# Two-layer AdaLN kernel: residual rows spread through a scratch by transfers, gate rows on GpSimd, a reordered prologue, and one barrier per stage end

## The chip, the cores and the metric

One program runs on one core of a Trainium2 chip. The metric is the device time of one execution in microseconds; of the kernel before there are three timed runs and one profiled execution. Every engine (TensorE = PE, VectorE = DVE, ScalarE = ACT, GpSimd = POOL, SyncE = SP) takes its own instructions strictly in the order in which the program lists them, and semaphores tie them together. All data transfers are issued from SP.

## The reference, cut to what matters

Two transformer layers with adaptive modulation run over x of 4 batches x 512 tokens x 256 features. Ahead of both, each layer l turns a small condition c (4 x 256) into six rows of 256 per batch:

```python
mod = silu(c) @ wmod[l]                 # 4 x 1536: shift, scale, gate, shift, scale, gate
h   = layernorm(x) * (1 + scale) + shift
x   = x + gate * attention(h)           # layer 0: decayed linear attention, 32 heads of 64
...                                     # then the feed-forward part, then layer 1
```

The shift and scale rows are needed at once, feature by feature (tile `modT`). The gate rows, clipped and partly multiplied by three outer rows (`out_gamma`, `out_beta`, `bo`), are needed on all 128 partitions and only where a residual is added: the first use is in the last pair of heads of the decay attention. They live in `BR`, 128 partitions x 6 rows x 4 batches x 256.

## The kernel before, in words

The program is a list of stages, each opened by `run(...)`. A stage consists of phases; each phase appends its piece to every engine's instruction list, so the order of the phases in `run` is the order on each engine. At the end of a stage every engine drains, a barrier follows, and then each phase gives its semaphores back: `sems` (L89) registers `give_back`, which clears the phase's semaphores on POOL and runs a barrier of all engines. The first stage (the prologue) has eight phases with semaphores, the middle stage two, the last stage three; four more sets are given back at the very end of the program.

Prologue, in the order of its phases: `statistics` and `load_inputs` (transfers of c, x, both modulation weights, the constants), `normalise` (per-token mean and rstd on POOL; ACT writes the normalised rows `acc`, all four batches one after the other, L332), `modulation` 0 (PE L220: c times wmod, 4 x 1536 in three pieces; ACT L177 copies each piece to `m_rows`; PE L229 transposes four rows; DVE L184 and L187 make `modT`), `to_features` (PE L357 transposes `acc`; ACT L368 and DVE L382 apply scale and shift; DVE L386 casts to the high part `hTh`; the low part `hTl` is the difference, batches 0 and 2 on POOL L396, 1 and 3 on DVE L378), `modulation` 1, `residual_rows`, `first_loads0` (the transfers of the first pair of heads' weights).

`residual_rows` runs the function `gates` of both layers on DVE (L192 to L209, rows of 4 x 256), splits the six rows in a high and a low part (L249, L251), and spreads them: twelve times PE multiplies a selector by the two parts (L277) and ACT copies 128 x 512 from PSUM to `BR` (L266).

The second stage is `decay_attention`: 16 pairs of heads x 4 batches. Its first work is `stage(0)`: ACT casts the landed weights to `a_w_hi` (L616, L617), POOL makes `a_w_lo` (L720), then PE projects (L103 to L105). SP loads the two large `wqk` tensors of layer 1 (L461, 2 MB each) at once, and then in a loop the next pair's weights, which ACT picks up in step 2 of the running pair.

Of the kernel before, what the change touches and what calls it, by code (L numbers as in the profile page):

```python
# [152 lines left out]
def modulation(nc, g, ctx, block, l):  # L153
# [34 lines left out]

    def gates(dve):

        for j, k in enumerate((2, 5)):
            dve.tensor_scalar(sn[:, j, :], m4[:, k * D:(k + 1) * D], 0.0, 2.0, ALU.is_ge, ALU.mult).then_inc(s_sn, 1)  # L192
            dve.tensor_scalar(ng[:, j, :], m4[:, k * D:(k + 1) * D], -1.0, 0.25, ALU.mult, ALU.max).then_inc(s_ng, 1)
# [38 lines left out]


def residual_rows(nc, g, ctx, block):

    def sb(n, s, d=F32):
        return ctx.enter_context(nc.sbuf_tensor("r_" + n, s, d))
    R4 = g["R4"]
    Rh = sb("rows_hi", [B, 6, D], F32R)
    Rl = sb("rows_lo", [B, 6, D], F32R)  # L240
    sel = sb("selectors", [B, B * P], F32R)
    ps = g["modulation_ps"]
    s_sel, s_hi, s_lo, s_bc, s_copied = sems(nc, ctx, *["r_" + n for n in "sel hi lo spread copied".split()])

    @block.vector
    def _(dve):
        def split(pair):
            r = slice(2 * pair, 2 * pair + 2)
            dve.tensor_copy(Rh[:, r], R4[:, r]).then_inc(s_hi, 1)  # L249
            dve.wait_ge(s_hi, pair + 1)  # L250
            dve.tensor_tensor(Rl[:, r], R4[:, r], Rh[:, r].bitcast(F32), ALU.subtract).then_inc(s_lo, 1)  # L251

        dve.tensor_copy(sel[:], g["const"][0:B, CE:CE + B * P]).then_inc(s_sel, 1)
        for l, (gates, s_rows) in enumerate(g["gates"]):
            dve.wait_ge(s_rows, 3)
            gates(dve)
            dve.wait_ge(g["s_R"][l], 2)

            for pair in ((0,), (1, 2))[l]:
                split(pair)  # L260

    @block.scalar
    def _(act):
        for i in range(12):
            act.wait_ge(s_bc, i + 1)
            act.copy(g["BR"][:, 2 * (i // 4):2 * (i // 4) + 2, i % 4, :],  # L266
                     ps[:, i % 2, :].rearrange("p (a n) -> p a n", a=2)).then_inc(s_copied, 1)

    @block.tensor
    def _(pe):  # L270
        pe.wait_ge(s_sel, 1)
        for i in range(12):
            pe.wait_ge(s_lo, i // 4 + 1)
            reach(pe, s_copied, i - 1)
            b = i % 4
            for k, R in enumerate((Rh, Rl)):
                mm = pe.matmul(ps[:, i % 2, :], sel[:, b * P:(b + 1) * P],  # L277
                               R[:, 2 * (i // 4):2 * (i // 4) + 2, :].rearrange("p a n -> p (a n)"),
                               start=k == 0, stop=k == 1)
            mm.then_inc(s_bc, 1)  # L280
# [21 lines left out]
def normalise(nc, g, ctx, block, tag):  # L302
# [23 lines left out]

    @block.scalar
    def _(act):
        for b in range(B):
            act.wait_ge(s_nm, b + 1)  # L330
            for t in range(b * T, b * T + T):
                act.activation(xn[:, t, :], x[:, t, :], ACT.Identity, bias=nm[:, t:t + 1],  # L332
                               scale=rs[:, t:t + 1]).then_inc(s_xn, 1)
# [2315 lines left out]
```

## Time and profile before

| what | value |
|---|---|
| median of 3 runs | 1716.25 us (1716.15 to 1719.06) |
| profiled execution, its time | 1718.17 us |
| profiled execution, span from first to last instruction | 1716.4 us |
| PE busy | 1609.8 us (94%) |
| POOL busy | 747.9 us (44%) |
| prologue, from the start to the first matmul of the decay stage | 67.03 us |
| last ACT copy of the prologue ends | 59.60 us |

Times inside the profile count from the span's start. The span covers the instructions alone; the execution's own time is 1.8 us longer. A busy PE is not a PE at its peak, and its clock has two levels, 1.2 and 2.4 GHz, shown as a granted clock of 0.50 and 1.00.

### The profile page before, as it was taken

How to read it: one execution, taken by the hardware profiler on the slowest of the kernel's cores; microseconds unless marked ns; L12 is line 12 of the kernel's file. 1: busy time of each engine (PE TensorE's matmuls, PEld its weight loads, DVE VectorE, ACT ScalarE, POOL GpSimd, SP SyncE). 2: the span in 40 equal slices, each digit the busy share in tenths (PEclk: the TensorE clock that was granted, in tenths of full speed). 3: DMA queues.
4: the chain of work that ended last, by engine and by line, in shares of the span. 5: the costliest groups of instructions: out<-in, count | busy, mean ns of one | idle time of the engine just before them, and what ended most of it. 6: DMA issues, size and time to landing. Idle time of an engine off the chain costs nothing. (4 is left out here: it accounts for less than half of the span.)

```text
span 1716.4 us, 37539 instructions
## 1 busy us (share of the span) xinstructions
PE 1609.8 (94%) x12930; PEld 1390.4 (81%) x12930; DVE 1121.5 (65%) x2922; ACT 754.3 (44%) x1639; POOL 747.9 (44%) x719
## 2 busy tenths in 40 slices
PE   5699999999999999996778999999999999999896
PEld 2599999999999999984457888888888888887686
DVE  4466666666666666666664777777767777767886
ACT  3344444444444444424344454444444445444764
POOL 2255555555555555563353332222232222235465
PEclk8699999999999999998989999999999999999998
DMA  4200000000000000010101121212121212110001
GB/s 164 116 19 21 20 20 21 20 20 21 21 20 20 20 20 20 3 46 25 33 1 45 39 61 38 61 29 60 29 60 29 65 30 60 29 33 21 1 13 38
DMA packets 39308, 60.59 MB, mean 35 GB/s; under 512 B 5512, under 2 KB 27820, under 8 KB 38960
## 3 DMA queue, kind: packets, MB, share of 16 engines
q1 hardware_dynamic: 39216, 59.54, 11.8%
q8 instruction: 37, 0.61, 0.1%
q14 instruction: 55, 0.45, 0.1%
HBM read 40.64 MB, written 2.10 MB: 25 GB/s over the span
## 5 line engine op out<-in xcount | busy, mean ns | idle before, releaser
L2052 POOL TENSOR_TENSOR hTf<-c_v_raw,c_bv 128x512 f32<-128x512 f32 x64 | 81.1, 1267 | 442.3 <-ACT c_v_raw L1853 442.3
L1872 ACT ACTIVATE c_probs<-c_masked_scores,c_minus_max_scaled,rrms 128x256 f32<-128x256 f32 x256 | 151.1, 591 | 108.3 <-DVE c_minus_max_scaled L1996 108.1
L103 PE MATMUL a_ps<-a_w_hi,hTh 128*128 128x256 f32 x512 | 150.0, 293 | 8.1 <-POOL a_w_lo L720 8.1
L105 PE MATMUL a_ps<-a_w_hi,hTl 128*128 128x256 f32 x512 | 143.2, 280 | 0.0
L104 PE MATMUL a_ps<-a_w_lo,hTh 128*128 128x256 f32 x512 | 143.1, 280 | 0.0
L645 DVE TENSOR_TENSOR a_k<-a_ps,a_sig_kv 128x512 f32<-128x512 f32 x64 | 44.3, 692 | 149.1 <-ACT a_sig_kv L599 149.1
L599 ACT ACTIVATE a_sig_kv<-a_ps 128x512 f32<-128x512 f32 x128 | 76.6, 598 | 132.2 <-PE a_ps L105 132.2
L1792 PE MATMUL c_ps<-c_probsT,hTf 128*128 128x128 f32 x1024 | 125.2, 275 | 2.2 <-DVE c_probsT L2013 1.8
L1753 PE MATMUL c_ps<-c_kT_wrapped,c_qT 128*64 128x256 f32 x1024 | 124.6, 385 | 0.0
L1981 DVE TENSOR_TENSOR c_attnT_lo<-c_ps,c_attnT_hi 128x512 fp32r<-128x512 f32 x64 | 44.3, 692 | 120.8 <-ACT c_attnT_hi L1890 120.8
L1792 PEld LDWEIGHTS c_ps<-c_probsT,hTf 128*128 128x128 f32 x1024 | 119.5, 191 | 2.9 <-DVE c_probsT L2013 2.2
L737 POOL TENSOR_TENSOR a_y_lo<-hTf,a_y_hi 128x512 fp32r<-128x512 f32 x64 | 83.2, 1300 | 79.7 <-ACT a_y_hi L629 79.6
L1946 DVE SCALAR_TENSOR_TENSOR acc<-c_ps,c_row_sum_recip,acc 128x256 f32<-128x256 f32 x256 | 111.9, 479 | 7.8 <-PE c_ps L105 1.1
L748 POOL TENSOR_TENSOR a_qT_decayed<-hTf,a_decays 128x512 f32<-128x512 f32 x64 | 81.7, 1276 | 80.8 <-DVE hTf L653 80.8
L660 DVE TENSOR_TENSOR hTf<-a_ps,masks 128x512 f32<-128x512 f32 x128 | 82.5, 687 | 50.6 <-PE a_ps L524 50.6
L103 PEld LDWEIGHTS a_ps<-a_w_hi,hTh 128*128 128x128 f32 x512 | 97.2, 190 | 16.4 <-POOL a_w_lo L720 8.8
L743 POOL TENSOR_TENSOR a_k_decayed<-a_k,a_decays 128x512 f32<-128x512 f32 x64 | 66.7, 1042 | 88.0 <-DVE a_k L645 79.2
L1992 DVE CUSTOM_DVE_ANT_0 c_masked_scores<-c_ps,const 128x256 f32<-128x256 f32 x256 | 99.6, 420 | 3.7 <-issue 3.7
L105 PE MATMUL a_ps<-hTh,a_w_lo 128*128 128x512 f32 x256 | 101.0, 395 | 0.0
L103 PE MATMUL a_ps<-hTh,a_w_hi 128*128 128x512 f32 x256 | 100.5, 393 | 0.0
L104 PE MATMUL a_ps<-hTl,a_w_hi 128*128 128x512 f32 x256 | 100.1, 391 | 0.0
L606 ACT ACTIVATE a_gate<-a_ps 128x512 f32<-128x512 f32 x64 | 38.2, 597 | 136.5 <-PE a_ps L105 136.5
(384 smaller groups left out, 5135.6 us busy)
## 6 DMA issues: line engine op xcount, KB each, us to landing
hTf<-hTf SPq DMA_DIRECT2D x96, 128.0 KB, 2.3
w_landing<-in_w SPq DMA_DIRECT2D x16, 512.0 KB, 3.2
then_keys_norm_and_first<-in_w SPq DMA_DIRECT2D x16, 384.0 KB, 3.6
then_keys_norm_and_first<-in_wqk SPq DMA_DIRECT2D x2, 2056.0 KB, 10.5
hTf<-hTf SPq DMA_DIRECT2D x64, 64.0 KB, 2.1
BR<-in_wmod SPq DMA_DIRECT2D x2, 1536.0 KB, 9.9
then_keys_norm_and_first<-in_w_ffn SPq DMA_DIRECT2D x16, 192.0 KB, 2.5
wo_landing<-in_wo SPq DMA_DIRECT2D x16, 128.5 KB, 2.1
```

Of the source, the lines that this page charges most:

```text
L103: pe.matmul(out, lh, rh, start=start, stop=False)
L104: pe.matmul(out, lh, rl, start=False, stop=False)
L105: return pe.matmul(out, ll, rh, start=False, stop=stop)
L660: ins = dve.tensor_tensor(s[:].rearrange("p (c i) -> p c i", c=T), ps[:, bsc + i, :].rearrange("p (c i) -> p c i", c=T), bcast(mk[:, i * P ...
L737: pool.tensor_tensor(yl[:], y, yh[:].bitcast(F32), ALU.subtract).then_inc(s_yl, 1)
L748: pool.tensor_tensor(qs[:, b % 2, :].rearrange("p (c i) -> p c i", c=T), q.rearrange("p (c i) -> p c i", c=T), bcast(dec[:, 0:P], 1, T), A ...
L1753: mm = pe.matmul(score_tile(t)[r:r + HALF], qT[:, n:n + HALF], kx[:, n:n + KEYS], start=True, stop=True)
L1792: mm = pe.matmul(out[:, tiles, q], values[:, b % 2, j, r * P:(r + 1) * P], pT[:, slots, q], start=j == 0 and values is v, stop=j == T - 1, ...
L1872: act.activation(pr[:, t, :], Sm[:, t, :], ACT.Exp, bias=nmq[:, t:t + 1], scale=rr[:, 2, b * T + t:b * T + t + 1], accum_out=den[:, r, t:t ...
L1946: ins = dve.scalar_tensor_tensor(d, ps[:, bo + t // 2, (t % 2) * D:(t % 2 + 1) * D], rd[:, r, t:t + 1], d, ALU.mult, ALU.add)
L1992: dve.tensor_tensor_reduce(Sm[:, t, :], score_tile(t), cn[:, CM:CM + KEYS], 1.0, MASKED, ALU.add, ALU.min, nmx[:, t:t + 1]).then_inc(s_min, 1)
L2052: pool.tensor_tensor(v[:, b % 2, 2 * r:2 * r + 2], v0[:], bcast(bv[:], 1, 2), ALU.add).then_inc(s_v, 1)
```

## The change

Five things are done.

1. `residual_rows` is removed. The gate rows go to three small tiles in the first partitions of `shared` (the `wqk` tile). In the decay stage SP stores them to a scratch in HBM, waits for the three stores, and loads each batch's six rows back to all 128 partitions of `BR`; only then does it load `wqk`, over the rows' place.
2. `gates` leaves DVE: POOL computes them inside each `modulation`, except the two absolute-value rows, which stay on DVE. The fused operation of DVE becomes two on POOL: ten POOL operations of 4 x 256 for layer 0, nine for layer 1.
3. ACT normalises only batch 0 first; batches 1 and 2 come between the copies of `modulation` 0, and batch 3 after the first operation of `to_features`.
4. The first pair's weights are cast and split in the prologue (`first_loads0`, now ahead of `modulation` 1), and not in `stage(0)`. The zeroing of `sqacc` on POOL moves behind the first decays.
5. Each stage ends with one barrier for all its semaphore sets, and the whole program with one more.

```diff
 def sems(nc, ctx, *names):
-    def give_back():
-        nc.clear_and_free_semaphores(got)
-        nc.all_engine_barrier()
-    ctx.callback(give_back)
+    ctx.callback(nc.clear_and_free_semaphores, got)
 def modulation(nc, g, ctx, block, l):
     @block.scalar
             act.copy(m4[:, n * 512:(n + 1) * 512], ps[0:B, bank_of[n], :]).then_inc(s_rows, 1)
+            if l == 0 and n > 0:
+                g["rows_of_batch"](act, n)
...
+    @block.gpsimd
+    def _(pool):
+        pool.wait_ge(s_rows, 3)
+        for j, k in enumerate((2, 5)):
+            pool.tensor_scalar(sn[:, j, :], m4[:, k * D:(k + 1) * D], 0.0, 2.0, ALU.is_ge, ALU.mult).then_inc(s_sn, 1)
+            pool.tensor_scalar(ng[:, j, :], m4[:, k * D:(k + 1) * D], -1.0, 0.25, ALU.mult, ALU.max).then_inc(s_ng, 1)
+        pool.wait_ge(s_sn, 2)
+        for j in range(2):
+            pool.tensor_scalar(sn[:, j, :], sn[:, j, :], 1.0, None, ALU.subtract).then_inc(s_sn, 1)
+        pool.wait_ge(s_sn, 4)
+        pool.wait_ge(s_ab, 2)
...
+        for j in range(2):
+            pool.tensor_tensor(dst[j], sn[:, j, :], ab[:, j, :], ALU.mult).then_inc(s_gb, 1)
...
-def residual_rows(nc, g, ctx, block):
...
 def to_features(nc, g, ctx, block, tag, shift, slots=2):
+            if b == 0:
+                g["rows_of_batch"](act, 3)
 def decay_attention(nc, g, ctx, block):
     @block.sync
+        for i, rows in enumerate(g["R4"]):
+            sp.dma_start(g["rows"][:, 2 * i:2 * i + 2, :], rows).then_inc(s_kept, 16)
+        sp.wait_ge(s_kept, 48)
+        for b in range(B):
+            sp.dma_start(g["BR"][:, :, b, :], g["rows"][b].partition_broadcast(P)).then_inc(s_spread, 16)
...
+        decays(0, 0, 0)
         pool.memset(sqacc[:], 0.0).then_inc(s_zsq, 1)
         pool.wait_ge(s_zsq, 1)
-        stage(0)
-        decays(0, 0, 0)
 def first_loads0(nc, g, ctx, block):
+    @block.scalar
+        act.wait_ge(s_lw, 16)
+        act.copy(wh[:, 512:1024], land[:, 512:1024]).then_inc(s_whi, 1)
+        act.copy(wh[:, 0:512], land[:, 0:512]).then_inc(s_whi, 1)
+    @block.gpsimd
+        for i, c in enumerate((slice(512, 1024), slice(0, 512))):
+            pool.wait_ge(s_whi, i + 1)
+            pool.tensor_tensor(wl[:, c], land[:, c], wh[:, c].bitcast(F32), ALU.subtract).then_inc(s_w, 1)
 def build(nc, args, out):
+        ctx.callback(nc.all_engine_barrier)
         def run(*phases):
             with ExitStack() as stack:
+                stack.callback(nc.all_engine_barrier)
             run((statistics, "n0_"), (load_inputs,), (normalise, "n0_"), (modulation, 0), (to_features, "n0_", 0),
-                (modulation, 1), (residual_rows,), (first_loads0,))
+                (first_loads0,), (modulation, 1))
```

On POOL this stood from the low parts of `to_features` on: the end of the prologue with its eight clears (the rows marked ISA, each followed by a barrier), then the decay stage's first work.

```order
-L396 TENSOR_TENSOR hTl<-hTf,hTh 128x2x512 x2
-L2527 UNCONDITIONAL_BRANCH
-L94 ISA x8
-L714 UNCONDITIONAL_BRANCH
-L774 MEMSET sqacc 128x2048
-L720 TENSOR_TENSOR a_w_lo<-w_landing,a_w_hi 128x512 x2
-L743 TENSOR_TENSOR a_k_decayed<-a_k,a_decays 128x512
```

In the change the same stretch of POOL reads so; `wqk_then_keys_norm_and_first` is the tile `shared`, and the layer-0 gates (the same ten operations, with `m_abs`) stand ahead of its first row.

```order
+L355 TENSOR_TENSOR hTl<-hTf,hTh 128x2x512 x2
+L768 UNCONDITIONAL_BRANCH
+L773 TENSOR_TENSOR a_w_lo<-w_landing,a_w_hi 128x512 x2
+L190 UNCONDITIONAL_BRANCH
+L195 TENSOR_SCALAR m_sign<-m_rows 4x256
+L196 TENSOR_SCALAR m_neg<-m_rows 4x256
+L195 TENSOR_SCALAR m_sign<-m_rows 4x256
+L196 TENSOR_SCALAR m_neg<-m_rows 4x256
+L199 TENSOR_SCALAR m_sign<-m_sign 4x256 x2
+L206 TENSOR_TENSOR wqk_then_keys_norm_and_first<-m_sign,sqacc 4x256 x2
+L213 TENSOR_TENSOR wqk_then_keys_norm_and_first<-wqk_then_keys_norm_and_first,i_outer_rows 4x256
+L2510 UNCONDITIONAL_BRANCH
```

What moved: the two `a_w_lo` operations now stand inside the prologue, and the nine gate operations of layer 1 are the last work of POOL ahead of the stage's end.

On ACT, in the prologue, this stood between the first normalised rows and the casts of the weights.

```order
-L332 ACTIVATE acc<-x,n_minus_mean_rstd,n_rstd 128x256 x16
-L173 UNCONDITIONAL_BRANCH
-L177 COPY m_rows<-m_ps 4x512 x3
-L361 UNCONDITIONAL_BRANCH
-L368 ACTIVATE hTf<-n_t_ps,modT 128x512 x4
-L173 UNCONDITIONAL_BRANCH
-L177 COPY m_rows<-m_ps 4x512 x3
-L262 UNCONDITIONAL_BRANCH
-L266 COPY BR<-m_ps 128x2x256 x12
```

In the change the rows of batches 1 to 3 come later, and the twelve copies to `BR` are gone.

```order
+L173 COPY m_rows<-m_ps 4x512 x2
+L284 ACTIVATE acc<-x,n_minus_mean_rstd,n_rstd 128x256 x4
+L173 COPY m_rows<-m_ps 4x512
+L284 ACTIVATE acc<-x,n_minus_mean_rstd,n_rstd 128x256 x4
+L318 UNCONDITIONAL_BRANCH
+L325 ACTIVATE hTf<-n_t_ps,modT 128x512
+L284 ACTIVATE acc<-x,n_minus_mean_rstd,n_rstd 128x256 x4
+L325 ACTIVATE hTf<-n_t_ps,modT 128x512 x3
+L762 UNCONDITIONAL_BRANCH
+L765 CAST a_w_hi<-w_landing 128x512
+L766 CAST a_w_hi<-w_landing 128x512
```

What moved: the third copy of `m_rows`, which stood behind 16 operations, now stands behind 8.

On SP, at the start of the decay stage, the change puts seven transfers ahead of the two of `wqk` and of the loop that loads the second pair's weights.

```order
+L405 UNCONDITIONAL_BRANCH
+L419 DMA residual_rows<-wqk_then_keys_norm_and_first 4x512 x3
+L422 DMA BR<-residual_rows 128x6x256 x4
+L424 DMA wqk_then_keys_norm_and_first<-in_wqk 128x4112 x2
+L425 UNCONDITIONAL_BRANCH
+L425 ISA
+L411 ISA
+L411 DMA w_landing<-in_w 128x1024
```

What moved: `w_landing` of the second pair is issued behind 3.15 MB of `BR` besides the 4.2 MB of `wqk` that stood ahead of it before.

## Rows read from the trace of the kernel before

**Rows 1.** The page: PE's granted clock in 40 slices.

```profile
PEclk8699999999999999998989999999999999999998
```

**Rows 2.** Timeline, prologue: start us, us, engine, line, out<-in, count [idle before <-releaser].

```profile
9.09 6.28 PE L220 MATMUL m_ps<-BR,i_silu 128*4 128x512 f32 x8 [9.09 <-DMA BR<-in_wmod]
...
16.60 6.13 ACT L332 ACTIVATE acc<-x,n_minus_mean_rstd,n_rstd 128x256 f32<-128x256 f32 x12 [5.42 <-POOL n_minus_mean_rstd L325]
...
20.39 0.23 POOL L325 TENSOR_SCALAR n_minus_mean_rstd<-n_mean_rstd 128x4 f32<-128x4 f32 x1
22.64 1.04 ACT L177 COPY m_rows<-m_ps 4x512 f32<-4x512 f32 x2
...
26.86 0.58 ACT L177 COPY m_rows<-m_ps 4x512 f32<-4x512 f32 x1 [3.19 <-PE m_ps L220]
...
28.54 0.19 DVE L184 COPY modT<-m_ps 128x32 f32<-128x32 f32 x1 [10.60 <-PE m_ps L229]
...
30.52 0.81 DVE L382 TENSOR_SCALAR hTf<-n_t_ps,modT 128x512 f32<-128x512 f32 x1 [1.51 <-PE n_t_ps L357]
31.43 0.69 DVE L386 CAST hTh<-hTf 128x1024 fp32r<-128x1024 f32 x1
32.21 2.36 POOL L396 TENSOR_TENSOR hTl<-hTf,hTh 128x1024 fp32r<-128x1024 f32 x1 [11.58 <-DVE hTh L386]
32.95 2.17 DVE L386 CAST hTh<-hTf 128x1024 fp32r<-128x1024 f32 x1
33.99 5.31 PE L220 MATMUL m_ps<-BR,i_silu 128*4 128x512 f32 x12
40.56 1.23 DVE L378 TENSOR_TENSOR hTl<-hTf,hTh 128x1024 fp32r<-128x1024 f32 x1
...
59.01 0.59 ACT L266 COPY BR<-m_ps 128x512 f32<-128x512 f32 x1 [0.27 <-PE m_ps L277]
```

**Rows 3.** Timeline, first 10 us of the decay stage.

```profile
63.83 1.80 POOL L774 MEMSET sqacc<- 128x2048 f32 x1 [23.86 <-POOLq L95]
...
64.76 3.47 DVE L701 MEMSET acc<- 128x4096 f32 x1 [12.71 <-PEq L95]
...
67.03 0.58 PE L103 MATMUL a_ps<-a_w_hi,hTh 128*128 128x256 f32 x1 [8.06 <-POOL a_w_lo L720]
...
73.30 0.69 DVE L645 TENSOR_TENSOR a_k<-a_ps,a_sig_kv 128x512 f32<-128x512 f32 x1 [4.66 <-ACT a_sig_kv L599]
```

**Rows 4.** Groups by line and shape: shapes, count | busy us, mean ns | idle before.

```profile
L731 POOL TENSOR_TENSOR a_wo_lo<-a_wo_scaled,a_wo_hi 128x256 fp32r<-128x256 f32 x16 | 11.7, 734 | 2.3
...
L727 POOL TENSOR_TENSOR a_wo_scaled<-wo_landing 128x256 f32<-128x256 f32 x16 | 9.8, 615 | 47.9 <-PE a_ps L105 47.9
```

**Rows 5.** L94 on POOL, prologue's end: ns min/median/max, first and last start.

```profile
L94 POOLq DRAIN  x8: 58/71/208, 59.8 to 63.2; - x8
L94 POOLq EVENT_SEMAPHORE_RANGE_CLEAR  x8: 45/64/94, 59.9 to 63.5; - x8
```

**Rows 6.** L94 on POOL at the program's end, same columns.

```profile
L94 POOLq DRAIN  x7: 60/70/86, 1713.3 to 1715.9; - x7
```

**Rows 7.** Timeline of ACT: it takes the second pair's weights.

```profile
106.67 0.63 ACT L616 CAST a_w_hi<-w_landing 128x512 fp32r<-128x512 f32 x1
```

**Rows 8.** Transfers: KB each, median us from issue to landing.

```profile
then_keys_norm_and_first<-in_w SPq DMA_DIRECT2D x16, 384.0 KB, 3.6
then_keys_norm_and_first<-in_wqk SPq DMA_DIRECT2D x2, 2056.0 KB, 10.5
...
then_keys_norm_and_first<-in_rows SPq DMA_DIRECT2D x16, 128.0 KB, 3.9
```

**Rows 9.** Windows of 1 us: busy time by engine, granted clock, DMA share, GB/s.

```profile
14.00:15.00 1.00, 1.00 (x3) 0.13 (x1) 0.97 (x7) 0.00 (x0) 0.30 (x2) 1.00 1.15 375
37.00:38.00 1.00, 1.00 (x4) 0.25 (x3) 1.00 (x2) 0.38 (x1) 1.00 (x1) 1.00 0.00 0
72.00:73.00 1.00, 1.00 (x6) 0.91 (x6) 0.00 (x0) 0.44 (x1) 0.00 (x0) 0.72 1.00 428
```

More of the change, by code:

```diff
@@ L187, in _ @@
             dve.tensor_scalar(c[:, j:j + 2, :], c[:, j:j + 2, :], 1.0, None, ALU.add).then_inc(s_modT, 1)
[L189 to L193, printed above, removed]
         dve.wait_ge(s_ng, 2)
@@ L231, in _ @@
         mm.then_inc(s_tr, 1)
-def residual_rows(nc, g, ctx, block):
[L236 to L280, printed above, removed]
 def statistics(nc, g, ctx, block, tag):
@@ L325, in _, with rows_of_batch @@
             pool.tensor_scalar(nm[:, t], mr[:, t], -1.0, None, ALU.mult).then_inc(s_nm, 1)
+    def rows_of_batch(act, b):
+        act.wait_ge(s_nm, b + 1)
+        for t in range(b * T, b * T + T):
+            act.activation(xn[:, t, :], x[:, t, :], ACT.Identity, bias=nm[:, t:t + 1],
+                           scale=rs[:, t:t + 1]).then_inc(s_xn, 1)
+    g["rows_of_batch"] = rows_of_batch
     @block.scalar
     def _(act):
[L329 to L333, printed above, removed]
+        rows_of_batch(act, 0)
 def to_features(nc, g, ctx, block, tag, shift, slots=2):
@@ L411, in decay_attention @@
     land, oland, mk = g["first0"]
-    sb("w_lead", [P, 8])
-    wh = sb("w_hi", [P, 1024], F32R)
-    wl = sb("w_lo", [P, 1024], F32R)
+    wh, wl = g["a_w"]
     dec = sb("decays", [P, P + 2])
@@ L440, in decay_attention @@
             "wo_hi_done k_decayed_done q_decayed_done "
-            "sq_summed squares_total mean_done gained").split()])
+            "sq_summed squares_total mean_done gained rows_kept rows_spread").split()])
+    s_w, s_whi = g["s_a_w"]
     N = HP
@@ L615, in stage @@
             reach(act, s_pg, 4 * h)
-            act.copy(wh[:, 512:1024], land[:, 512:1024]).then_inc(s_whi, 1)
-            act.copy(wh[:, 0:512], land[:, 0:512]).then_inc(s_whi, 1)
+            if not (isinstance(h, int) and h == 0):
+                act.copy(wh[:, 512:1024], land[:, 512:1024]).then_inc(s_whi, 1)
+                act.copy(wh[:, 0:512], land[:, 0:512]).then_inc(s_whi, 1)
             reach(act, s_qs, 4 * h)
@@ L785, in first_loads0 @@
     land, oland, mk = g["first0"]
-    a, (s_l,) = g["args"], sems(nc, ctx, "first0_landed")
+    a, (s_l, s_lw) = g["args"], sems(nc, ctx, "first0_landed", "first0_w_landed")
+    wh, wl = g["a_w"]
+    s_w, s_whi = g["s_a_w"]
     @block.sync
     def _(sp):
-        sp.dma_start(land[:, 0:1024], a["w0"][0]).then_inc(s_l, 16)
+        sp.dma_start(land[:, 0:1024], a["w0"][0]).then_inc(s_lw, 16)
         sp.dma_start(land[:, 1024:1024 + P + 2], a["dec0"][0]).then_inc(s_l, 16)
@@ L793, in _ @@
         sp.dma_start(mk[:], a["mask0"][0]).then_inc(s_l, 16)
-        sp.wait_ge(s_l, 64)
+        sp.wait_ge(s_l, 48)
+    @block.scalar
+    def _(act):
+        act.wait_ge(s_lw, 16)
+        act.copy(wh[:, 512:1024], land[:, 512:1024]).then_inc(s_whi, 1)
+        act.copy(wh[:, 0:512], land[:, 0:512]).then_inc(s_whi, 1)
+    @block.gpsimd
+    def _(pool):
+        pool.wait_ge(s_lw, 16)
+        for i, c in enumerate((slice(512, 1024), slice(0, 512))):
+            pool.wait_ge(s_whi, i + 1)
+            pool.tensor_tensor(wl[:, c], land[:, c], wh[:, c].bitcast(F32), ALU.subtract).then_inc(s_w, 1)
 def residual_features(nc, g, ctx, block):
@@ L2502, in build @@
     with ExitStack() as ctx:
+        ctx.callback(nc.all_engine_barrier)
         def sb(n, s, d=F32):
             return ctx.enter_context(nc.sbuf_tensor(n, s, d))
-        g = {"args": args, "out": out, "const": sb("const", [P, CW]), "x": sb("x", [P, NT, D]),
+        g = {"args": args, "out": out, "rows": nc.dram_tensor("residual_rows", (B, 6, D), F32, kind="Internal").ap(),
+             "const": sb("const", [P, CW]), "x": sb("x", [P, NT, D]),
              "modT": sb("modT", [P, 16, B]), "BR": sb("BR", [P, 6, B, D]), "mhalf": sb("mhalf", [P, NT]),
@@ L2538, in build @@
                 ("masks0", 2 * P + 1))]
-            g["R4"] = g["sqacc"][0:B, 0:6 * D].rearrange("p (r d) -> p r d", r=6)
+            attention0.enter_context(nc.sbuf_tensor("a_w_lead", [P, 8], F32))
+            g["a_w"] = [attention0.enter_context(nc.sbuf_tensor("a_w_" + n, [P, 1024], F32R)) for n in ("hi", "lo")]
+            g["R4"] = [shared[0:B, 2 * i * D:2 * (i + 1) * D].rearrange("p (r d) -> p r d", r=2) for i in range(3)]
             run((statistics, "n0_"), (load_inputs,), (normalise, "n0_"), (modulation, 0), (to_features, "n0_", 0),
-                (modulation, 1), (residual_rows,), (first_loads0,))
+                (first_loads0,), (modulation, 1))
             run((decay_attention,))
```

27 lines of the change are left out of this document (13 added, 14 removed).

## The prediction

> **What bounds the kernel now.** I read the page first. PE's granted clock is at its full level in nearly every slice except the first two [rows 1]: the steady stages are bound by PE, and the change touches none of their instructions. So I went to where PE does not run: the first 67 us, and the stage ends.
>
> The timeline of the prologue shows three parts. (a) Until 42.2 us, work that the decay stage needs: PE's first modulation product from 9.09, the normalised rows on ACT from 16.60 to 22.73, the third copy of the modulation rows at 26.86, `modT` at 28.54, and then the features, whose last low part ends on DVE at 41.79 [rows 2]. A chain, mostly waiting: ACT's copies of pieces 0 and 1 start at 22.64 though PE had them at 15.37, because 16 row operations stand ahead of them in ACT's order. (b) From 42.2 to 59.60, only the gate rows and their spread, ending with ACT's twelfth copy at 59.01 + 0.59 [rows 2]. Nothing in the decay stage needs these before its last pair of heads. (c) From 59.60 to the first matmul at 67.03: 4.23 us of drain, eight clears and eight barriers until POOL's first work at 63.83, then 3.2 us in which the weights are cast and split, which PE waits for (8.06 us idle, released by `a_w_lo`) [rows 3]. All of (b), most of (c) and a part of (a) are what the change can win.
>
> **The change part by part.** I follow the new prologue on each engine, with the old start of batch data kept, since its transfers are the same.
>
> *ACT and PE.* The row operations take 6.13 / 12 = 0.51 us each, so a batch 2.05 us [rows 2]. Batch 1 still starts at 16.60 and ends at 18.65. Piece 2 of the modulation: eight passes took 6.28 us, 0.79 each, so four end near 18.5; its copy of 0.58 us runs from 18.65 to 19.23, where it ended at 27.44 before. That is 8.2 us earlier. `modT` starts near 20.3 instead of 28.54.
>
> *POOL, layer 0 gates.* POOL is free at 20.39 + 0.23 = 20.6. No row shows its scalar operation on 4 x 256. From below it is 0.23 us (128 x 4 on POOL [rows 2]); from above 0.73 us, the slower two-input operation on 128 x 256 [rows 4]. I take 0.5 us, between, as one input is read and not two, and for the two-input ones 0.7 us (rows: 0.615 and 0.734). Ten operations: 6 x 0.5 + 4 x 0.7 = 5.8, with waits between them 6.3 us, so 27 us. DVE needs the second `m_neg` for its two absolute values: four operations after 20.6, at 22.7, and is through with them at about 23.5.
>
> *DVE.* Its first feature operation was at 30.52, the last low part ended at 41.79: 11.27 us [rows 2]. It starts now at about 23.5 and ends near 35. It is not the last any more. ACT's rows of batch 3, 2.05 us, stand ahead of ACT's second feature operation, which then comes at 24.2; DVE reaches its second cast only at about 25, so I cost them at nothing (without that cover, at most 1 us).
>
> *POOL again.* Low parts of batches 0 and 2: 2.36 us and, as then, about 3.3, thus 27 + 5.7 = 32.7. Then `a_w_lo`, two operations of 1.27, 35.2 us; their weights landed by 21 us and ACT's casts (two of 0.63 us [rows 7] behind its last feature operation near 29.5) are ready. Then the nine gate operations of layer 1: 6 x 0.5 + 3 x 0.7 + waits = 5.6 us. They also need PE's second product, twelve passes behind the last transposes, near 28.3. Before, they took 5.31 us, 0.44 each, and the window 37 to 38 us shows the full level [rows 2, 9]; then the last copy ends near 34.5 and POOL is the last. At the lower level, 0.79 each, they would end at 37.7 and the gates at 43.9. I take the end of the prologue at 42.3, one third of the way from 40.8 (35.2 + 5.6) to 43.9, with half a microsecond for POOL operations that DVE holds up.
>
> *A rule against the change.* When DVE's cast ran beside POOL's low part, it took 2.17 us instead of 0.69, ending half a microsecond after POOL's [rows 2]; so gates on POOL can hold DVE up and be held up. The Trainium skill, SBUF — State Buffer, section Who interferes with whom, says that DVE's two-port modes and GpSimd exclude each other for a whole instruction. By that rule, the trace agrees. The rival below prices it from the rows.
>
> *Stage end.* Seven periods of drain, clear and barrier took 63.2 - 59.8 = 3.4 us, 0.486 each, of which 0.071 + 0.064 = 0.135 are drain and clear [rows 5]: a barrier costs 0.35 us. Seven of them go and one clear (seven phases are left): the gap of 4.23 becomes 1.65 us.
>
> *Weights already staged.* PE needs nothing more after the barrier: the 3.2 us from 63.83 to 67.03 [rows 3] become 0.1. First matmul: 42.3 + 1.65 + 0.1 = 44.05, against 67.03: **23.0 us**. DVE's clearing of `acc`, 3.47 us from 0.93 after the stage's start, and the 0.38 of the states behind it, end 4.8 us after it; the first `a_k` comes 73.30 - 67.03 = 6.3 after the first matmul: hidden still, with 1.6 us to spare. POOL's 1.80 us for `sqacc` now stands behind the first decays, where POOL (44% busy) has room; uncovered it would cost 1.8. PE starts at the lower level in both kernels after an idle stretch; the window 72 to 73 shows it rising [rows 9]. If it kept the full level across the shorter gap, up to half of 5.2 us would be won, 2.6.
>
> *Other ends.* The middle stage loses one barrier, 0.35. At the end seven periods ran from 1713.3, six of them in 2.6 us, 0.43 each [rows 6], so a barrier is 0.30 there; five go, one clear (of `a_w`) is added: 1.5 - 0.135 = 1.4 us. The other stages had one barrier and keep it.
>
> *Transfers.* SP stores three pieces and waits; with three issues and at most 3.6 us to land [rows 8] the loads of `BR` start some 4.5 us into the stage. Before the second pair's weights are then 3.15 + 4.2 + 0.5 = 7.9 MB. At the 428 GB/s of the window 72 to 73, in which `wqk` was moving, that is 18.4 us, 25 us into the stage with landing. ACT takes these weights 106.67 - 67.03 = 39.6 us after the first matmul [rows 3, 7]. Cost nothing; cover 15 us. The pieces of `BR` are 1 KB like the rows of x, which moved at 375 GB/s [rows 9]. `BR` is used hundreds of microseconds later. The Trainium skill, DMA: Bandwidth & Descriptors, section Why a DMA increments its semaphore by 16 and not by 1, lets the slowest dimension set the number of engines, here 128 copies, so all 16; no row shows this for so large a spread.
>
> **Sum.** 23.0 + 0.35 + 1.4 = 24.7 us. The profiled execution took 1718.17 us, which gives 1693.5; the median of the runs is 1.9 us lower, 1716.25, which gives **1691.5 us**.
>
> **The rivals.**
> - *POOL becomes the bound and is held up.* All 19 gate operations at 0.73, and each of DVE's four casts and two low parts, as in the pair at 32.95, costs POOL or DVE half a microsecond: 19 x 0.73 = 13.9 instead of 9.9, plus 2 to 3. The prologue ends at about 49 with everything against it, 46.5 with half. Gain 20.5, time 1695.7. For it: that cast, stretched threefold. Against: 4-partition rows may be quicker, and DVE is through when layer 1's gates run. Chance 0.18.
> - *The second pair's weights come late* (the side on which it ends slower). The spread reads one 6 KB source 128 times. The nearest row is `in_rows`, 128 KB spread from 1 KB: 3.9 us, where 384 KB of `in_w` issued just ahead took 3.6 [rows 8]. Were all of the 3.9 its rate, it would be 34 GB/s, and 3.15 MB would take 93 us: a stall of near 70 us in ACT, behind which the high parts of the outputs and then PE wait. It stalls from below 135 GB/s (23 us left for the spread after 4.5 and 12 for the rest), and outweighs the 24.7 us from below 66 GB/s. Against it: three times the bytes landed in less time, so most of the 3.9 cannot be rate. Partial stall 0.05, time about 1703; slower 0.04, time about 1725.
> - *More is won*: gate operations near 0.3 us, no hold-ups, PE at full level at the stage's start. End at 40, plus 1 for the clock: gain 28, time 1688. Chance 0.08.
> - *The early part does not do what it says*: some wait keeps ACT's third copy late, the 8 us stay, only the spread, the barriers and the staging are won. Gain 17, time 1699. For it, nothing in the rows except that data of batch 2 arrives near 18.6; chance 0.04.
>
> **How the numbers follow.** The forecast (gain of 22 to 27) has 0.61. The range runs from 1687, a little past the case where more is won, to 1699, the end of POOL's rival and the kept 8 us; outside are the stalls and some part of the tails, under 2 in 10. A difference of 0.2% (3.4 us) is what a measurement can tell. Faster by more: 0.95. Within: 0.01. Slower: 0.04, all of it the transfer's rival.
>
> **What would show it.** First matmul of the decay stage at 42 to 47 us; last work of the prologue on POOL, layer 1's gate operations; the third copy of the modulation rows near 19; one barrier behind seven clears, with 1.5 to 1.9 us from the last work to the first; the second pair's casts on ACT 39 to 40 us after the first matmul, not later; from there to the end the same length as before, less 0.35 and 1.4. The forecast is wrong if POOL's scalar rows take over 0.7 us, if the cast on DVE stretches again and again, or if `w_landing` arrives later than 39 us into the stage.

## The result, and the profile after

The changed kernel takes 1702.47 us (median of 4 runs, 1702.09 to 1702.60), the kernel before 1716.24: a ratio of 0.9915, 95% interval 0.9903 to 0.9927. It is 13.8 us faster, where 24.7 was forecast, and outside the forecast range, whose upper end was 1699. The profiled execution took 1702.56 us with a span of 1699.5, 16.9 us less than before. Of the 3.1 us between 16.9 and 13.8, 1.9 is that the profiled execution of before stood above its median, and 1.3 that 3.06 us lie outside the new span, against 1.77.

The timeline of the new prologue and of the stage's start answers to [rows 2, 3] (start us, us, engine, line, out<-in, count, idle before):

```profile
18.61 0.56 ACT L173 COPY m_rows<-m_ps 4x512 f32<-4x512 f32 x1
...
20.60 1.08 POOL L195 TENSOR_SCALAR m_sign<-m_rows 4x256 f32<-4x256 f32 x1
...
24.86 0.94 DVE L188 TENSOR_TENSOR m_abs<-m_rows,m_neg 4x256 f32<-4x256 f32 x2 [4.45 <-POOL m_neg L196]
...
28.69 4.10 DVE L345 CAST hTh<-hTf 128x1024 fp32r<-128x1024 f32 x1
29.22 0.71 POOL L211 TENSOR_TENSOR then_keys_norm_and_first<-m_neg,i_outer_rows 4x256 f32<-4x256 f32 x1
...
29.90 2.34 POOL L355 TENSOR_TENSOR hTl<-hTf,hTh 128x1024 fp32r<-128x1024 f32 x1
...
34.39 3.26 POOL L355 TENSOR_TENSOR hTl<-hTf,hTh 128x1024 fp32r<-128x1024 f32 x1 [2.15 <-DVE hTh L345]
...
37.61 3.91 POOL L773 TENSOR_TENSOR a_w_lo<-w_landing,a_w_hi 128x512 fp32r<-128x512 f32 x2
38.23 2.17 DVE L337 TENSOR_TENSOR hTl<-hTf,hTh 128x1024 fp32r<-128x1024 f32 x1
...
48.99 0.71 POOL L213 TENSOR_TENSOR then_keys_norm_and_first<-then_keys_norm_and_first,i_outer_rows 4x256 f32<-4x256 f32 x1
51.98 0.96 SPq L419 DMA_DIRECT2D residual_rows<-then_keys_norm_and_first  x3
52.00 0.30 ACT L583 COPY a_decays<-w_landing 128x130 f32<-128x130 f32 x1 [14.71 <-PEq L2508]
52.03 0.55 PE L99 MATMUL a_ps<-a_w_hi,hTh 128*128 128x256 f32 x1 [14.02 <-PEq L2508]
```

Read down POOL. From 20.60 to 49.70 it has one pause that counts, the 2.15 us ahead of its second low part, and the first matmul comes at 52.03: 15.0 us earlier than the 67.03 of [rows 3], where 23.0 were forecast. The groups of POOL from 41 to 50 us, by line and shape (count | busy us, mean ns | idle before), show what it does there:

```profile
L195 POOL TENSOR_SCALAR m_sign<-m_rows 4x256 f32<-4x256 f32 x2 | 2.1, 1071 | 0.0
L196 POOL TENSOR_SCALAR m_neg<-m_rows 4x256 f32<-4x256 f32 x2 | 2.1, 1066 | 0.0
L199 POOL TENSOR_SCALAR m_sign<-m_sign 4x256 f32<-4x256 f32 x2 | 1.7, 866 | 0.0
L206 POOL TENSOR_TENSOR then_keys_norm_and_first<-m_sign,sqacc 4x256 f32<-4x256 f32 x2 | 1.4, 712 | 0.1
L213 POOL TENSOR_TENSOR then_keys_norm_and_first<-then_keys_norm_and_first,i_outer_rows 4x256 f32<-4x256 f32 x1 | 0.7, 712 | 0.1
```

The two-input operation costs the 0.7 us that was taken. The scalar operation costs 1.07 us with two steps and 0.87 with one, where 0.5 was taken and 0.73 was the upper bound.

From the last work to the first, one barrier stands behind seven clears (L2508 on POOL, 45 to 53 us; ns min/median/max, first and last start), where [rows 5] had eight of each:

```profile
L2508 POOLq DRAIN  x8: 40/61/122, 50.0 to 51.7; - x8
L2508 POOLq EVENT_SEMAPHORE_RANGE_CLEAR  x7: 45/64/95, 50.1 to 51.6; - x7
```

From there to the end little differs. The last stage's drain begins at 1697.5, which is 1645.5 us after the first matmul, against 1713.3 - 67.03 = 1646.3 before [rows 3, 6]; behind it stand 2.0 us, against 3.1. So 16.9 = 15.0 + 0.8 + 1.1. Of the 0.8, the barrier that is gone from the middle stage has 0.23 (POOL idles there for 3.28 us, before for 3.51), and 0.75 can be put down to the clock. These two make a little more than the 0.8; the last stage is 0.6 us longer than before, for which no row here shows a cause. Windows of 1 us from the first matmul on, of the changed kernel (the granted clock is the third figure from the end):

```profile
55.03:56.03 1.00, 1.00 (x7) 1.00 (x7) 1.00 (x1) 0.53 (x1) 0.00 (x0) 0.50 0.81 274
56.03:57.03 1.00, 1.00 (x9) 0.96 (x9) 0.73 (x2) 0.10 (x1) 0.00 (x0) 0.98 1.03 339
```

PE stays at its lower level (1.2 GHz, shown as 0.50) for 4.0 us; before, the same windows turn in 72.03 to 73.03 at a mean of 0.74, so after 5.5 us. At half the clock, 1.5 us more cost 0.75.

### The profile page after: what moved, and what is told of

Read it like the earlier page. It is cut to its first block and busy times, and to the rows that moved or that the text cites. A ratio compares the mean times of both kernels' runs of the same rounds, so it can differ in the third digit from the quotient of the medians.

```text
span 1699.5 us, 37332 instructions
## 1 busy us (share of the span) xinstructions
PE 1596.0 (94%) x12906; PEld 1382.8 (81%) x12906; DVE 1117.3 (66%) x2900; ACT 746.7 (44%) x1627; POOL 765.8 (45%) x738
```

## The experiments

In each diff `-` is the changed kernel (or, where said, the kernel before) and `+` the experiment.

**e1: all gates on DVE, in place.** The ten and nine operations go back to DVE with its fused operation, but stay inside each `modulation`.

```diff
-    @block.gpsimd
-    def _(pool):
-            pool.tensor_scalar(sn[:, j, :], m4[:, k * D:(k + 1) * D], 0.0, 2.0, ALU.is_ge, ALU.mult).then_inc(s_sn, 1)
...
-            pool.tensor_scalar(sn[:, j, :], sn[:, j, :], 1.0, None, ALU.subtract).then_inc(s_sn, 1)
...
-            pool.tensor_tensor(dst[j], sn[:, j, :], ab[:, j, :], ALU.mult).then_inc(s_gb, 1)
...
+    @block.vector
+    def _(dve):
+            dve.tensor_scalar(sn[:, j, :], m4[:, k * D:(k + 1) * D], 0.0, 2.0, ALU.is_ge, ALU.mult).then_inc(s_sn, 1)
...
+            dve.scalar_tensor_tensor(dst[j], sn[:, j, :], 1.0, ab[:, j, :], ALU.subtract, ALU.mult).then_inc(s_gb, 1)
```

> The changed kernel with all gate rows back on VectorE, each layer's inside its own modulation, with the old fused operation; everything else is kept. Theory A (the price of GpSimd's scalar operation on 4 x 256, 1.07 and 0.86 us where 0.5 was taken, set the end of the prologue, by its own length and by VectorE waiting for m_neg): layer 0's rows take 3.3 us of VectorE from 20.4 us, the features start at 23.7 instead of 25.7, GpSimd is free for its low parts, layer 1's rows take 3 us behind the second modT. Last work near 40 us instead of 49.7, first matmul near 42 instead of 52.0, time about 1692.5. Theory B (the features and the hold-ups between the two engines' low parts set the end, whoever computes the gates): last work not before 46 us, time not under 1699.

Measured: 1690.99 us (1690.81 to 1692.03, 5 runs), ratio 0.9849 [0.9836, 0.9861]. Its timeline:

```profile
20.67 0.28 DVE L191 TENSOR_SCALAR m_sign<-m_rows 4x256 f32<-4x256 f32 x1
...
23.92 0.79 DVE L341 TENSOR_SCALAR hTf<-n_t_ps,modT 128x512 f32<-128x512 f32 x1
...
30.09 3.26 POOL L355 TENSOR_TENSOR hTl<-hTf,hTh 128x1024 fp32r<-128x1024 f32 x1 [2.15 <-DVE hTh L345]
...
33.32 3.91 POOL L773 TENSOR_TENSOR a_w_lo<-w_landing,a_w_hi 128x512 fp32r<-128x512 f32 x2
33.94 2.17 DVE L337 TENSOR_TENSOR hTl<-hTf,hTh 128x1024 fp32r<-128x1024 f32 x1
...
36.24 1.08 DVE L185 TENSOR_SCALAR modT<-modT 128x8 f32<-128x8 f32 x2
...
39.85 0.41 DVE L209 TENSOR_TENSOR then_keys_norm_and_first<-then_keys_norm_and_first,i_outer_rows 4x256 f32<-4x256 f32 x1
...
42.17 0.55 PE L99 MATMUL a_ps<-a_w_hi,hTh 128*128 128x256 f32 x1 [6.75 <-PEq L2508]
```

The layer-0 gates take 3.3 us on DVE, where POOL took 9.3 (20.60 to 29.93), and the first matmul is at 42.17. From POOL's first low part on, the waits and hold-ups between DVE and POOL are as long as in the changed kernel (2.15, 3.26, 3.91, 2.17), so they are not what separates 42.17 from 52.03. DVE's casts are shorter, above all the second, 2.17 where the changed kernel has 4.10. This version beats both kernels, by 25.3 us against the one before and by 11.5 against the changed one.

**e2: both layers' gates on DVE, behind the second `modT`.**

```diff
+    g.setdefault("gates", []).append(gates)
+    if l:
+        @block.vector
+        def _(dve):
+            for rows in g["gates"]:
+                rows(dve)
```

> The same, but both layers' gate rows stand on VectorE behind the second modT. Theory A: nothing stands ahead of the features, they start near 21.5 us and end near 33; both layers' rows then take 6.3 us from about 35: last work near 41, first matmul near 43.5, time about 1694. Theory B: as for the other placement, not under 1699.

Measured: 1692.67 us (1692.03 to 1693.21, 4 runs), ratio 0.9857 [0.9843, 0.9871]. The first matmul is at 44.11, 1.9 us later than in e1. The features start at 22.18 and the gates run from 35.53 to 42.20. Wherever DVE does the gates, they are cheap.

**e3: both layers' gates on POOL, at its end.** The same, with POOL, and the absolute values on DVE behind the second `modT`.

> The changed kernel with both layers' gate rows on GpSimd behind its last low part and the split of the weights. If only the length of the 19 operations on GpSimd counts (theory A, its first half): GpSimd is free at about 33 us, and 9.2 + 8.2 us of rows end near 50.5, as now: time 1702 to 1704. If VectorE's wait for m_neg and the hold-ups make most of the loss (theory A, its second half), then the time falls to 1697 or less, since both are gone here.

Measured: 1704.86 us (1700.93 to 1706.27), ratio 0.9925 [0.9912, 0.9937], so it is no faster than the changed kernel; the rival, that waits and hold-ups make most of the loss, wanted 1697 or less. Its first matmul is at 55.41. Its timeline of POOL:

```profile
36.02 1.08 POOL L196 TENSOR_SCALAR m_sign<-m_rows 4x256 f32<-4x256 f32 x1
...
44.85 1.07 POOL L196 TENSOR_SCALAR m_sign<-m_rows 4x256 f32<-4x256 f32 x1
...
52.37 0.71 POOL L214 TENSOR_TENSOR then_keys_norm_and_first<-then_keys_norm_and_first,i_outer_rows 4x256 f32<-4x256 f32 x1
```

The 19 operations take 17.1 us in one row (36.02 to 53.08), with DVE waiting beside them, against 9.9 in the sum and 13.9 in the prediction's worst case. This is the price with next to nothing in the way.

**e4: the barriers back.** `give_back` with its barrier after each clear, as before.

```diff
-    ctx.callback(nc.clear_and_free_semaphores, got)
+    def give_back():
+        nc.clear_and_free_semaphores(got)
+        nc.all_engine_barrier()
+    ctx.callback(give_back)
```

> The changed kernel with a barrier behind every semaphore set again. The prediction's price (0.30 to 0.35 us for each barrier over a clear): 6 in the prologue, 1 in the middle, 6 at the end: 4.2 us, time 1706.6. By the changed kernel's own rows (a clear without a barrier takes 0.21 us, 0.135 was taken): 0.275 each in the prologue, 3.3 us in all, time 1705.8. If the barriers overlapped with other waits: under 1 us.

Measured: 1703.55 us (1702.85 to 1704.88), ratio 0.9924 [0.9911, 0.9937]; the first matmul is at 53.73:

```profile
L94 POOLq DRAIN  x7: 54/68/127, 50.1 to 53.2; - x7
```

The last work ended at 49.86, so the gap is 3.87 us against 2.33: six barriers more are 1.54, or 0.26 each and not 0.35. The program's end, from the last stage's drain, takes 3.4 us (1698.0 to 1701.4) instead of 2.0, so the rows give 1.5 + 1.4 us at the two ends. Yet the time differs from the changed kernel's by 1.1 us only, where 3.3 or 4.2 were expected: the stretch between first matmul and last drain was 1.2 us shorter (1644.3), which no edit explains, and the time outside the span was shorter as well (last section). The measurement cannot tell 1.1 us from nothing, nor does it exclude 3.3.

**e5: only layer 1's gates on DVE**, layer 0's on POOL as in the change.

```diff
+    if l == 0:
+        block.gpsimd(gates_pool)
+    else:
+        block.vector(gates)
```

> The changed kernel, but the nine gate operations of layer 1 run on DVE (with the fused operation), those of layer 0 stay on POOL. Theory A (the price of POOL's scalar operation, 1.07 and 0.86 us where 0.5 was taken, is what makes the prologue long): layer 0's part of it stays, layer 1's goes. DVE is free of the low part of batch 3 at 40.4, its layer-1 gates take 3.0 us as in the kernel with all gates on DVE, so they end near 44.5 instead of 49.70; first matmul near 46.9, time 1697.4. So layer 1 has 5.1 us of the 9.9 that moving all the gates won, layer 0 the rest. Rival B (mutual hold-up of DVE and POOL is the cause): layer 1's gates on POOL run while DVE is idle, so moving them wins at most what the operations on DVE are quicker by the lower bound, under 2 us: 1700.5 or more.

Measured: 1697.57 us (1693.07 to 1698.24, 4 runs), ratio 0.9885 [0.9870, 0.9900]; first matmul at 46.55:

```profile
41.62 0.28 DVE L219 TENSOR_SCALAR m_sign<-m_rows 4x256 f32<-4x256 f32 x1
...
44.23 0.41 DVE L237 TENSOR_TENSOR then_keys_norm_and_first<-then_keys_norm_and_first,i_outer_rows 4x256 f32<-4x256 f32 x1
46.51 0.94 SPq L448 DMA_DIRECT2D residual_rows<-then_keys_norm_and_first  x3
```

Layer 1's gates on POOL cost 5.5 us (52.03 to 46.55), in a stretch where DVE does next to nothing, so this is price and no hold-up. Layer 0's are the other 4.4 (46.55 to 42.17).

**e6: the row order back.** ACT writes all four batches' rows first.

```diff
-        rows_of_batch(act, 0)
+        for b in range(B):
+            rows_of_batch(act, b)
```

> The changed kernel, but ACT writes all four batches of normalised rows first, as in the kernel before. If the third copy of the modulation rows heads the whole chain (gates of layer 0, low parts, a_w_lo, gates of layer 1, all on POOL one behind the other), it comes 8.2 us later, at 26.9 instead of 18.61, and the first matmul too: at 60.2, time 1710.7. Rival: POOL's hold-ups and waits hide a part of it, because features and casts are ready earlier relative to POOL: first matmul near 56, time 1706.5. If the row order does nothing: 1702.5.

Measured: 1709.24 us (1706.81 to 1709.94), ratio 0.9957 [0.9943, 0.9970]:

```profile
26.92 0.57 ACT L173 COPY m_rows<-m_ps 4x512 f32<-4x512 f32 x1 [3.19 <-PE m_ps L221]
27.58 1.08 POOL L193 TENSOR_SCALAR m_sign<-m_rows 4x256 f32<-4x256 f32 x1 [6.89 <-ACT m_rows L173]
...
59.01 0.55 PE L99 MATMUL a_ps<-a_w_hi,hTh 128*128 128x256 f32 x1 [14.25 <-PEq L2505]
```

The copy comes 8.3 us later and the first matmul 7.0 us later, where 8.2 were expected. The difference stands in POOL's rows: here its first gate operation waits for the copy and starts at 27.58; in the changed kernel it starts at 20.60, behind POOL's own statistics, while the copy has ended at 19.17. So in the changed kernel the copy has 1.4 us to spare on this path. The new row order is worth half of the whole gain.

**e7: the spread four times**, each waiting for the one before.

```diff
+        for again in range(1, 4):
+            sp.wait_ge(s_spread, 16 * B * again)
+            for b in range(B):
+                sp.dma_start(g["BR"][:, :, b, :], g["rows"][b].partition_broadcast(P)).then_inc(s_spread, 16)
```

> The changed kernel, but the spread of the gate rows is done four times, one after the other, each waiting for the one before; 12.6 MB instead of 3.15 MB stand ahead of wqk and of the second pair's weights. In the changed kernel the transfers were through at 76.3 and ACT took the second pair's weights at 90.94, so cover is about 14 us. Each repetition is expected to take 9 to 11 us (7.3 at 430 GB/s and the landing of the last), 27 to 33 in all: the second pair's weights come 13 to 18 us late, which PE waits for once: time 1716 to 1720, and the stall is seen on ACT at the cast of the second pair. Rival: the spread is cheaper than its bytes (or the waiting is made good later in the stage): below 1706. Other rival: a spread running beside the matmuls slows the engines, then time goes up by more than the stall.

Measured: 1724.53 us (1722.66 to 1725.50), ratio 1.0046 [1.0030, 1.0061]: slower than before. First the loads of the second pair's weights on SP, in the changed kernel and then in e7; then e7's ACT, and its longest wait of PE:

```profile
60.37 0.35 SPq L411 DMA_DIRECT2D w_landing<-in_w  x1
```

```profile
97.08 0.35 SPq L411 DMA_DIRECT2D w_landing<-in_w  x1
...
113.43 0.62 ACT L584 CAST a_w_hi<-w_landing 128x512 fp32r<-128x512 f32 x1 [21.21 <-DMA w_landing<-in_dec]
...
PE a_ps L99 <- POOL a_w_lo L688: 20.8, 1, 20.8
```

Three more spreads delay the load by 36.7 us, 12.2 each where 9 to 11 were expected, and PE stalls 20.8; the time is 22.1 us above the changed kernel's, past the 1716 to 1720 that were expected, and the 1.3 us beside the stall are within what kernels differ by without an edit (last section). From the stall follows the cover, 36.7 - 20.8 = 15.9 us, against the prediction's 15. The mechanism on which the slower side rested is real, and one spread stays well clear of it.

**e8: POOL's prices.** Eight more operations behind `a_w_lo`, timed by themselves.

```diff
+        two, one = (-1.0, 0.25, ALU.mult, ALU.max), (-1.0, None, ALU.mult)
+        for form, p, n in ((two, B, 128), (two, B, 512), (one, B, 128), ((0.0, 2.0, ALU.is_ge, ALU.mult), B, 128),
+                           (two, P, 128), (one, P, 128)):
+            pool.tensor_scalar(q[0:p, o:o + n], land[0:p, 0:n], *form)
+            o += n
+        for p in (B, P):
+            pool.tensor_tensor(q[0:p, o:o + 128], land[0:p, 0:128], land[0:p, 128:256], ALU.mult)
```

> The changed kernel with eight more operations on POOL behind a_w_lo, in which DVE is nearly idle: tensor_scalar with two operations on 4x128, 4x512 and 128x128, with one on 4x128 and 128x128, is_ge and mult on 4x128, and two-input multiplication on 4x128 and 128x128. Only their durations count. If the price hangs on elements per partition (two operations 1.07 us at 256): about 0.6 at 128 and 2.0 at 512, and the same 0.6 on 128 partitions; one operation about 0.5 at 128, two inputs 0.4. If a fixed part makes it: 0.9 to 1.0 at 128 and 1.2 at 512. If few partitions cost more than many: 128x128 under half of 4x128. First matmul about 6 us later than in the changed kernel, 58.

The groups by shape, and the line's durations (min/median/max):

```profile
L778 POOL TENSOR_SCALAR sqacc<-w_landing 4x512 f32<-4x512 f32 x1 | 1.9, 1908 | 0.0
L778 POOL TENSOR_SCALAR sqacc<-w_landing 4x128 f32<-4x128 f32 x3 | 1.8, 601 | 0.0
L778 POOL TENSOR_SCALAR sqacc<-w_landing 128x128 f32<-128x128 f32 x2 | 1.1, 579 | 0.0
...
L781 POOL TENSOR_TENSOR sqacc<-w_landing 4x128 f32<-4x128 f32 x1 | 0.4, 443 | 0.0
L781 POOL TENSOR_TENSOR sqacc<-w_landing 128x128 f32<-128x128 f32 x1 | 0.4, 442 | 0.0
...
L778 POOL TENSOR_SCALAR sqacc<-w_landing x6: 521/638/1908, 41.5 to 45.7; 4x128 f32<-4x128 f32 x3, 128x128 f32<-128x128 f32 x2, 4x512 f32<-4x512 f32 x1
```

The number of partitions does not matter: 442 and 443 ns. The two-step operation takes 638 ns on 128 columns (the median of six; the three at 4x128, two with two steps and one with one, average 601), 1070 on 256 (the changed kernel's gates) and 1908 on 512: about 0.21 us and 3.3 ns a column. The one-step operation: 521 and 866, so 2.7 ns a column. The two-input operation: 443 and 712, so 2.1 ns. On POOL the operation with one tile input is the dearer one, even with a single step.

**e9: the barriers alone.** The kernel before, with the diff's part 5 and nothing else.

```diff
...
-    ctx.callback(give_back)
+    ctx.callback(nc.clear_and_free_semaphores, got)
...
+        ctx.callback(nc.all_engine_barrier)
+                stack.callback(nc.all_engine_barrier)
```

> The kernel before with part 5 of the change alone: one barrier per stage end and one more for the program. By the prediction's prices (0.35 us each of seven in the prologue, 0.35 in the middle, 0.30 each of five at the end): 4.3 us, 0.25% faster. By what putting the barriers back into the changed kernel showed (1.5 us for six in the prologue, 0.26 each, and little at the other ends): 1.8 + 0.26 + 1.0 = 3.1 us, 0.18% faster. If clears wait longer for each other without the barriers between: 1 to 2 us.

Measured: 1712.63 us (1711.72 to 1714.84, 10 runs), ratio 0.9976 [0.9966, 0.9985]. That is 4.2 us, near the 4.3 of the prediction's prices, but the interval reaches from 2.6 to 5.8 us and holds the 3.1 as well. POOL's first work in the stage starts at 60.14, where the last copy ended at 58.10: a gap of 2.04 against 4.23, so seven barriers are 2.19, or 0.31 each.

**e10 and e11: the staging back.** The first pair's weights are cast and split in `stage(0)` again; e10 is the changed kernel with that, e11 is e1 with that.

```diff
 def decay_attention(nc, g, ctx, block):
+        stage(0)
         decays(0, 0, 0)
         pool.memset(sqacc[:], 0.0).then_inc(s_zsq, 1)
 def first_loads0(nc, g, ctx, block):
...
-            pool.tensor_tensor(wl[:, c], land[:, c], wh[:, c].bitcast(F32), ALU.subtract).then_inc(s_w, 1)
```

> The changed kernel with part 4 undone: the first pair's weights are cast and split at the start of the decay stage again, as in the kernel before. Theory A (POOL is the chain of the new prologue, so a_w_lo there costs the chain what it saves behind the barrier): POOL's a_w_lo of 3.91 us leaves the prologue, layer 1's gates start at 37.65, end near 45.9, the stage starts near 48.2, and the first matmul comes 3.2 us later as before, near 51.4 instead of 52.03: time 1701.9, no difference from the changed kernel (1702.5) that can be told. Rival (staging is worth its 3.1 us in full, POOL would wait for the rows of layer 1 anyway): 1705.6.

> The kernel with all gates on DVE (1690.99 us, first matmul 42.17), with the first pair's weights cast and split at the start of the decay stage again. There DVE is the last of the prologue and POOL's a_w_lo lies beside it, only stretching DVE's low part and modT (2.17 instead of 1.23, 1.08 instead of 0.3). Theory A: without it the prologue ends 1.6 us earlier, the first matmul comes 3.2 us after the stage's start: net 1.6 later, 43.8, time 1692.6. Rival (staging fully hidden there): 1694.1. Rival (no worth there either): 1691.

Measured: e10 1700.58 us (1699.26 to 1701.52), ratio 0.9905 [0.9890, 0.9920]; e11 1691.47 us (1690.96 to 1692.76), ratio 0.9851 [0.9838, 0.9865]. Of e10:

```profile
45.84 0.71 POOL L213 TENSOR_TENSOR then_keys_norm_and_first<-then_keys_norm_and_first,i_outer_rows 4x256 f32<-4x256 f32 x1
48.94 1.11 SPq L419 DMA_DIRECT2D residual_rows<-then_keys_norm_and_first  x3
...
49.65 2.50 POOL L683 TENSOR_TENSOR a_w_lo<-w_landing,a_w_hi 128x512 fp32r<-128x512 f32 x2 [3.10 <-ACT a_w_hi L579]
...
50.97 0.58 PE L99 MATMUL a_ps<-a_w_hi,hTh 128*128 128x256 f32 x1 [13.62 <-POOL a_w_lo L683]
```

The first matmul comes at 50.97, a microsecond earlier than with the staging. In the prologue the two operations take 3.91 us of POOL's chain, held up by DVE; behind the barrier they take 2.50 and PE waits 2.03 for the first of them. In e11 the first matmul is at 42.16, where e1 has 42.17; theory A had wanted 43.8. So staging is worth nothing in either kernel. By these rows the 3.2 us of [rows 3] were 2.0 of staging and 1.2 of the clearing of `sqacc`, which stood ahead of it on POOL; moving that clearing is the part that was won. It was not undone by itself.

## Why the prediction was wrong

**What bounds, and which parts can be won: right.** Only the prologue and the stage ends moved; from the first matmul to the last drain the two kernels differ by 0.8 us.

**The early part: right.** The third copy ran at 18.61 (18.65 forecast) and POOL was free at 20.6, as forecast; the row order is worth 7.0 us of the copy's 8.3 (e6). **POOL as the last, layer 1's gates as its last work: right.**

**The price of POOL's scalar operation: this step failed.** The prediction took 0.5 us, "between, as one input is read and not two", and drew its upper bound of 0.73 from a two-input operation [rows 4]. The operation took 1.07 us, and 0.87 with one step. Each layer has four of the one and two of the other: 6.0 us where 3.0 were counted, twice. The prediction had named scalar rows over 0.7 us as a sign that it is wrong. The reasoning by inputs had the wrong sign (e8): with one step each, the form with one tile input costs 2.7 ns a column and the form with two 2.1, and a second step adds 0.6. No row of before showed this form at any size near it, since the 128x4 of [rows 2], with 0.23 us, shows almost only the fixed part. Against the forecast the chain on POOL slipped so:

| end of | forecast | measured |
|---|---|---|
| layer 0's gates | 27.0 | 29.9 |
| low parts | 32.7 | 37.6 |
| `a_w_lo` | 35.2 | 41.5 |
| layer 1's gates | 42.3 | 49.7 |
| first matmul | 44.05 | 52.03 |

The forecast started layer 1's gates 1.5 us behind `a_w_lo`, 1.0 of it as a share of a wait for their rows and 0.5 for hold-ups; in the trace the rows' last copy ends at 37.29, before POOL wants it. The first and the fourth lines are the price: +2.9, and 8.2 us where 5.6 were counted, +2.6. With these 5.5 us taken off, an estimate, the time would be 1697.0, inside the range.

**The hold-ups: seen, and taken too small.** The low parts and `a_w_lo` cost 2.1 + 1.3 us more than in the sum. The 2.1 are a wait that the sum left out: it set POOL's two low parts one behind the other, 2.36 + 3.3, but POOL waits between them for DVE's third cast. The kernel before had the same wait:

```profile
36.71 3.26 POOL L396 TENSOR_TENSOR hTl<-hTf,hTh 128x1024 fp32r<-128x1024 f32 x1 [2.15 <-DVE hTh L386]
```

The 1.3 are `a_w_lo` beside DVE's last low part, 3.91 us instead of 2.5. DVE's second cast took 4.10 us instead of 0.69: it stands at 28.69, beside two gate operations and then the low part, and ends half a microsecond after it. By the rule of the Trainium skill, SBUF — State Buffer, section Who interferes with whom, whoever issues first has the shared ports for the whole instruction. The trace agrees for the first of the three POOL operations, which started at 28.53. The other two started at 29.22 and 29.90, after the cast, and still went ahead of it, so the measurement decides: POOL operations one behind the other kept DVE's cast out for 4.10 us. But e1 keeps nearly all hold-ups and is 11.5 us faster, so the rival "POOL becomes the bound and is held up" was right in its direction; its worst case, 49, used 0.73 and was too small as well.

The Trainium skill, GPSIMD Engine Reference, section Engine selection, has GpSimd about two times slower than DVE for two-input operations and roughly at line rate for one input. The trace does not agree on the second: 1.07 us for 4x256, where the same operation took DVE 0.28 us in e1, and 0.71 against 0.41 with two inputs. The measurement decides.

**The stage end:** 1.65 + 0.1 forecast, 2.33 measured. A barrier is 0.26 (e4) to 0.31 us (e9) and not 0.35, and eight drains with seven clears take from 50.0 to 51.7 by themselves. All ends together came to 4.2 us in e9, against 4.3.

**The staged weights:** forecast 3.1 won for 2.5 of POOL's time, measured 2.0 for 3.9 (e10). **The transfers: right.** ACT took the second pair's weights at 90.94, 38.9 us after the first matmul, without a wait; the cover was 15.9 us (e7), 15 forecast.

**Sum.** In spans: 24.7 forecast, 16.9 measured. 8.0 are the later first matmul and 0.3 the program's end (1.1 instead of 1.4); 0.45 came back in the stretch between (0.8 instead of 0.35), mostly from the clock. The 8.0 are 5.5 of price, 3.4 of waits and hold-ups and 0.6 at the stage end, less the 1.5 that were set aside and not needed. In the medians, 3.1 more are missing, of which the section on the result names two parts. Spans of the kernel before fall near 1714.5 and near 1716.4 us, and the profiled one was of the longer kind; the changed kernel's four runs have 1699.5 to 1700.6. What differs there is probably PE's clock in the prologue: e9 shows the shorter kind (below), and PE is on the old prologue's chain but not on the new one's. That was not tested by itself.

## What to carry to other kernels

Work is not free on an engine that is idle: price it there, in the very form that it will have, before it moves; where no row shows that form, the upper bound must come from more than a different operation. Then see whether the receiving engine becomes the chain, and measure the same work left where it was (here DVE, 3 us against 8 to 9). Add up what an engine waits for as well as what it does: the 2.15 us between the low parts stood in the trace of before. Of a change with five parts, run each one by itself. At the first matmul the row order was worth 7.0 us, staging none, gates on POOL minus 9.9; the barriers, alone in the kernel before, 4.2 us of its time. The spread by transfers was not undone by itself, so its worth is known only as what the others leave.
